# Table setup moved into the projection's block of a graph-attention kernel; first index loads issued first

## The diff under test

`project` only keeps its arguments, and `setup` runs one block that holds both stages. The transfers of the tables are issued by ScalarE instead of SyncE, with their waits in ScalarE's program; the constant fills go from VectorE to GpSimd; the edge transposes reuse the projection's PSUM tiles (`psT`, `psY`). Each part of the table work is put behind one group of the projection: loads behind group 0, conversion and the first table part behind group 21, stores behind 22, the broadcast and the second table part behind 23, transposes, copies and last stores behind 24. In `edges`, the three first index loads come ahead of the loads of the tables and attention weights. Cut to the core:

```diff
-def setup(...):            # a block of its own
+def project_and_set_up(...):
+        def groups(eng, slot, behind={}):
+            slot(0, 0, 0)
+            if 0 in behind:
+                behind[0]()
+            with eng.Fori(1, GROUPS // 2 - 1) as i:
+                slot(2 * i - 1, 1, i - 1)
+                slot(2 * i, 0, i)
+            for g in range(GROUPS - 4, GROUPS):
+                slot(g, g % 2, g // 2)
+                if g in behind:
+                    behind[g]()
...
         # VectorE
+            groups(dve, slot, {GROUPS - 4: block_rows, GROUPS - 2: extra_windows})
         # (block_rows is L171 to L190, extra_windows L191 to L211)
...
         @block.scalar
+            act.dma_start(dst_pad[0:EDGES]..., dst...).then_inc(filled, 16)
+            act.dma_start(src_pad[0:EDGES]..., src...).then_inc(filled, 16)
+            act.wait_ge(made, 4)
+            act.dma_start(dst_pad[EDGES:PADDED]..., far[:]).then_inc(filled, 16)
+            act.dma_start(src_pad[EDGES:PADDED]..., nil[:]).then_inc(filled, 16)
+            act.dma_start(xr_d[NODES:NODES + P, :], zx[:]).then_inc(done, 16)
+            act.dma_start(xr_d[NODES + P:NODES_UP, :], zx[...]).then_inc(done, 16)
+            def load_edges():      # wait for filled; L115 to L119
+            def convert():         # wait for ends_in; L144 to L149
+            def store_rows():      # wait for v >= 8; L121 to L124, L127 to L129
+            def spread_rows():     # wait for wrote; L126
+            def store_turned():
+                for i, (t, p) in enumerate(((turned_i, ps_src), (turned_f, ps_dst))):
+                    act.wait_ge(ends_turned, i + 1)
+                    for b in range(4):
+                        cs = slice(512 * b, min(512 * b + 512, CHUNKS))
+                        act.copy(t[:, cs], p[:, cs]).then_inc(turned_made, 1)
+                    act.wait_ge(turned_made, 4 * i + 4)
+                    act.dma_start((src_t, dst_t)[i][:, :], t[:]).then_inc(turned_out, 16)
+                act.wait_ge(v, 21)
+                # the three table rows, L135 to L137
+            groups(act, slot, {0: load_edges, GROUPS - 4: convert, GROUPS - 3: store_rows, GROUPS - 2: spread_rows, GROUPS - 1: store_turned})
         @block.tensor
+            def turn_edges():
+                pe.wait_ge(xT_made, 2 * GROUPS)
+                for i, p in enumerate((ps_src, ps_dst)):
+                    pe.wait_ge(ends_made, 4)
+                    if i == 1:
+                        pe.wait_ge(biased, T * GROUPS)
+                    for t in range(FULL):
+                        pe.transpose(p[:, P * t:P * t + P], ends_f[:, i, t, :], ident[:])
+                    pe.transpose(p[:, P * FULL:P * FULL + REST], ...).then_inc(ends_turned, 1)
+            groups(pe, slot, {GROUPS - 1: turn_edges})
     # edges, SyncE
-            sp.wait_ge(consts, 4)
-            # tables and attention weights, and the wait for them
             def run(k0, n, extra):
-                for k in range(3):
-                    load_idx(k0 + k, k, extra)
+                if extra:
+                    for k in range(3):
+                        load_idx(k0 + k, k, extra)
...
+            for k in range(3):
+                load_idx(k, k, False)
+            sp.wait_ge(consts, 4)
+            # tables and attention weights, and the wait for them
             run(0, BLOCKS, False)
```

More of the change, by code:

```diff
@@ L63, in give_back, with project, project_and_set_up @@
         self.nc.all_engine_barrier()
+def project(nc, passed, x, Wl, Wr, bl, br, att, xn_d, xl_d, xr_d, st_d):
+    KEPT["projection"] = (x, Wl, Wr, bl, br, att, xn_d, xl_d, st_d)
 def setup(nc, src, dst, src_pad, dst_pad, xr_d, rows_d, tabf_d, tabi_d):
+    with nc.semaphore("passed_first") as passed:
+        project_and_set_up(nc, passed, *KEPT["projection"], src, dst, src_pad, dst_pad, xr_d, rows_d, tabf_d, tabi_d)
+def project_and_set_up(nc, passed, x, Wl, Wr, bl, br, att, xn_d, xl_d, st_d, src, dst, src_pad, dst_pad, xr_d, rows_d, tabf_d, tabi_d):
+    T = 4
+    ROWS = T * P
+    GROUPS = -(-NODES // ROWS)
     sem = Semaphores(nc)
@@ L70, in setup @@
     dst_far = KEPT["dst_far"] = nc.dram_tensor("dst_far", (PADDED,), F32).ap()
+    FULL = CHUNKS // P
+    REST = CHUNKS - FULL * P
+    TAIL = PADDED - EDGES
+    TP = 64
     with ExitStack() as ctx:
         sb = lambda n, s, d=F32: ctx.enter_context(nc.sbuf_tensor(n, s, d))
-        FULL = CHUNKS // P
-        REST = CHUNKS - FULL * P
+        ps = lambda n, s, d=F32: ctx.enter_context(nc.psum_tensor(n, s, d))
+        xb = sb("xb", [P, 2, T, D]); xnb = sb("xnb", [P, 2, T, D]); xT = sb("xT", [P, 2, 2, ROWS])
+        W = sb("W", [P, 2, 2 * D]); bias = sb("bias", [P, 2, D]); att_row = sb("att_row", [P, D]); att_02 = sb("att_02", [P, D])
+        lr = sb("lr", [P, 2, T, 2, XW]); weighted = sb("weighted", [P, T, D])
+        stats = sb("stats", [P, T, 6]); mv = sb("mv", [P, 2, T, 2]); ve = sb("ve", [P, 2, T]); half = sb("half", [P, T]); rstd = sb("rstd", [P, 2, T])
+        ident = sb("ident", [P, P]); ones = sb("ones", [P, P])
+        empty = sb("empty", [P, SW]); empty_made = sem("empty_made"); st_filled = sem("st_filled")
+        psT = ps("psT", [P, 2, 2, 512]); psY = ps("psY", [P, T, 512])
+        consts = sem("consts"); cones = sem("cones"); wload = sem("wload"); att_made = sem("att_made")
+        x_in = [sem("x_in0"), sem("x_in1")]
+        xn_out = [sem("xn_out0"), sem("xn_out1")]
+        lr_out = [sem("lr_out0"), sem("lr_out1")]
+        stats_made = sem("stats_made"); mv_made = sem("mv_made"); ve_made = sem("ve_made"); rstd_made = sem("rstd_made"); xn_made = sem("xn_made")
+        turned = sem("turned"); xT_made = sem("xT_made"); y_made = sem("y_made"); biased = sem("biased"); weighted_made = sem("weighted_made"); lr_made = sem("lr_made")
@@ L80, in setup @@
-        tail = PADDED - EDGES
-        tp = 64
-        far = sb("far", [tp, tail // tp], I32); nil = sb("nil", [tp, tail // tp], I32)
+        far = sb("far", [TP, TAIL // TP], I32); nil = sb("nil", [TP, TAIL // TP], I32)
         zx = sb("zx", [P, XW])
@@ L85, in setup @@
         sp_f = sb("sp_f", [1, BLOCKS]); sp_i = sb("sp_i", [1, BLOCKS], I32); sh_i = sb("sh_i", [1, BLOCKS], I32)
-        rows = sb("rows", [1, 3, BLOCKS]); inc = sb("inc", [1, BLOCKS]); one = sb("one", [1, BLOCKS])
+        tabrows = sb("tabrows", [1, 3, BLOCKS]); inc = sb("inc", [1, BLOCKS]); one = sb("one", [1, BLOCKS])
         bc = sb("bc", [EXTRA, 3, BLOCKS]); m1 = sb("m1", [EXTRA, BLOCKS]); m2 = sb("m2", [EXTRA, BLOCKS]); m3 = sb("m3", [EXTRA, BLOCKS])
@@ L92, in setup, with rows @@
         block = ctx.enter_context(nc.Block())
+        def rows(a, g):
+            at = slice(NODES - ROWS, NODES) if isinstance(g, int) and g == GROUPS - 1 else bass.ds(g * ROWS, ROWS)
+            return a[at, :].rearrange("(q p) c -> p q c", p=P)
+        def groups(eng, slot, behind={}):
[9 more added lines that the diff above has]
+                    behind[g]()
@@ new lines, in project_and_set_up, with _, normed, slot @@
+        is_last = lambda g, n: isinstance(g, int) and g + n >= GROUPS
+        @block.sync
+        def _(sp):
+            for h in range(2):
+                sp.dma_start(W[:, h, 0:D], Wl[h * P:h * P + P, :]).then_inc(wload, 16)
+                sp.dma_start(W[:, h, D:2 * D], Wr[h * P:h * P + P, :]).then_inc(wload, 16)
+            sp.dma_start(xb[:, 0, :, :], rows(x, 0)).then_inc(x_in[0], 16)
+            sp.dma_start(xb[:, 1, :, :], rows(x, 1)).then_inc(x_in[1], 16)
+            for side, b in ((0, bl), (1, br)):
+                sp.dma_start(bias[:, side, :], b[None, :].to_broadcast([P, D])).then_inc(wload, 16)
+            sp.dma_start(att_row[:], att.rearrange("(o h) f -> o (h f)", o=1).to_broadcast([P, D])).then_inc(wload, 16)
+            def normed(g, b, u):
+                sp.wait_ge(xn_made, g + 1)
+                if is_last(g, 1):
+                    sp.wait_ge(xn_out[1 - b], 16 * u)
+                sp.dma_start(rows(xn_d, g), xnb[:, b, :, :]).then_inc(xn_out[b], 16)
+                if not is_last(g, 2):
+                    sp.dma_start(xb[:, b, :, :], rows(x, g + 2)).then_inc(x_in[b], 16)
+            state = lambda q: empty[:].rearrange("p (o c) -> p o c", o=1).to_broadcast([P, q, SW])
+            sp.wait_ge(empty_made, 2)
+            sp.dma_start(st_d[(GROUPS - 1) * ROWS:NODES_UP, :].rearrange("(q p) c -> p q c", p=P), state(NODES_UP // P - (GROUPS - 1) * T)).then_inc(st_filled, 16)
+            normed(0, 0, 0)
+            def slot(g, b, u):
+                if not is_last(g, 1):
+                    sp.dma_start(rows(st_d, g), state(T)).then_inc(st_filled, 16)
+                if not is_last(g, 1):
+                    normed(g + 1, 1 - b, u + b)
+                sp.wait_ge(lr_made, g + 1)
+                if is_last(g, 1):
+                    sp.wait_ge(lr_out[1 - b], 32 * u)
+                sp.dma_start(rows(xl_d, g), lr[:, b, :, 0, :]).then_inc(lr_out[b], 16)
```

(244 more changed lines are left out.)

192 lines of the change are left out of this document (4 added, 188 removed).

## The program it belongs to

```python
xn  = _layernorm(x)
x_l = (xn @ Wl + bl).reshape(N, HEADS, OUT_DIM)
x_r = (xn @ Wr + br).reshape(N, HEADS, OUT_DIM)
s = leaky_relu(x_l[src] + x_r[dst], 0.2)
e = einsum('ehd,hd->eh', s, att)
alpha = softmax of e over the edges of each destination
out = segment_sum(alpha[:, :, None] * x_l[src], dst)
# then bias, residual, layer norm, elu, and the experts
```

## Where the time went without the edit

| what | from, to (us of the span) | length |
|---|---|---|
| projection's block, up to the first transfer of `setup` | 0 to 221.83 | 221.8 us |
| `setup`, up to the first operation of `edges` | 221.83 to 260.40 | 38.6 us |
| VectorE's first table part within `setup` (L179 to L190) | 233.14 to 235.78 | 2.6 us |
| VectorE's second table part (L194 to L211) | 242.81 to 246.95 | 4.1 us |
| ScalarE's conversion and scaling (L145 to L149) | 239.93 to 244.89 | 5.0 us |
| edge lists padded in HBM (L105 issued to L115 issued) | 221.83 to 229.86 | 8.0 us |

### Its profile

The page is one execution under the profiler, slowest core; times in us unless marked ns, Lnnn a source line. Parts: engine busy times, 40 slices in busy tenths (PEclk is TensorE's granted clock), DMA queues, the critical chain, the costliest instruction groups (busy, mean ns, idle before and its releaser), DMA issues. The chain is left out here.

```text
span 3747.9 us, 77017 instructions
## 1 busy us (share of the span) xinstructions
PE 3250.7 (87%) x21109; PEld 2311.9 (62%) x21110; DVE 2582.1 (69%) x7162; ACT 1599.0 (43%) x2907; POOL 2241.6 (60%) x2109
## 2 busy tenths in 40 slices
PE   8937888889888888888898888884999999499998
PEld 4415666666666666666666666662444444288887
DVE  7936877787878788888788788775777777222222
ACT  1114444444444444444444444442666666222222
POOL 4527777777777777777777777760222222244443
PEclk9969999999999999999999999997999999799999
DMA  9965555555655555555555555563555554356664
GB/s 284 337 197 167 175 164 172 165 173 165 174 164 172 165 172 168 173 165 169 169 175 167 175 162 176 166 130 104 176 193 172 190 181 169 112 168 179 180 179 138
DMA packets 409424, 654.12 MB, mean 175 GB/s; under 512 B 110282, under 2 KB 295539, under 8 KB 409181
## 3 DMA queue, kind: packets, MB, share of 16 engines
q1 hardware_dynamic: 307965, 357.22, 30.4%
q0 software_dynamic: 101376, 296.04, 27.9%
HBM read 499.17 MB, written 156.73 MB: 175 GB/s over the span
## 5 line engine op out<-in xcount | busy, mean ns | idle before, releaser
L383 POOL DMA_INDIRECT xl<-xl_d,idx x1584 | 1765.1, 1114 | 491.7 <-issue 482.3
L552 ACT ACTIVATE s<-psz 128x512 f32<-128x512 f32 x792 | 474.7, 599 | 1173.4 <-PE pss L631 636.1
L614 PE MATMUL psz<-hotT,xrp 128*128 128x512 f32 x1584 | 585.2, 451 | 295.6 <-DMA xl<-xl_d,idx 270.0
L641 PE MATMUL psa<-px,hot 128*128 128x264 f32 x3168 | 804.6, 391 | 3.8 <-DVE px L534 3.8
L641 PEld LDWEIGHTS psa<-px,hot 128*128 128x128 f32 x3168 | 562.4, 191 | 73.2 <-DVE px L534 3.9
L614 PEld LDWEIGHTS psz<-hotT,xrp 128*128 128x128 f32 x1584 | 244.5, 195 | 418.8 <-issue 372.2
L616 PE MATMUL psz<-ident,xl 128*128 128x128 f32 x3168 | 494.6, 280 | 0.0
L616 PEld LDWEIGHTS psz<-ident,xl 128*128 128x128 f32 x3168 | 410.2, 145 | 113.2 <-issue 8.4
L534 DVE TENSOR_TENSOR px<-xl,px 128x1536 f32<-128x1536 f32 x264 | 450.8, 1746 | 0.4 <-ACT px L581 0.4
L1566 PE MATMUL x_psy<-wd,x_hT 128*128 x1680 | 399.1, 381 | 0.1
L1566 PEld LDWEIGHTS x_psy<-wd,x_hT 128*128 128x128 f32 x1680 | 304.4, 191 | 32.9 <-issue 0.5
(11 more groups left out here) (244 smaller groups left out, 4796.9 us busy)
## 6 DMA issues: line engine op xcount, KB each, us to landing
dstb<-dst_pad SPq DMA_DIRECT2D x132, 768.0 KB
H_d<-hrow SPq DMA_DIRECT2D x50, 1024.0 KB, 5.1
xl<-xl_d,idx POOLq DMA_INDIRECT x1584
st<-st_d SPq DMA_DIRECT2D x132, 136.0 KB
st_d<-new SPq DMA_DIRECT2D x132, 136.0 KB, 2.7
xrw<-xr_d SPq DMA_DIRECT2D x132, 128.0 KB
n_st<-st_d SPq DMA_DIRECT2D x25, 544.0 KB, 6.0
x_row<-routed_d SPq DMA_DIRECT2D x105, 129.0 KB, 2.9
```

The lines of the kernel that those rows point to most:

```text
L383: pool.indirect_dma_start(xl[:, r, j, :], None, xl_d[:, :], bass.IndirectOffsetOnAxis(idx[:, r, j:j + 1], 0)).then_inc(xl_in[r][j // 4], 16)
L552: act.activation(s[:, h, 512 * g:512 * g + 512], psz[:, n % 3, :], ACT.Relu, scale=0.8).then_inc(s_made, 1)
L614: pe.matmul(psz[:, n % 3, :], xrp[:, r, part, P * h:P * h + P], hotT[:, r, 512 * g:512 * g + 512], start=part == 0, stop=False)
L641: last = pe.matmul(psa[:, 0:HEADS * HS], hot[:, qc, j, :].bitcast(F32), px[:, qc, j, :, :].rearrange("p h f -> p (h f)"), start=j == 0, st ...
```

## Expected

The prediction took the serial stretch before the edge stage, then GpSimd's gathers, to bound the kernel. About 22 us from moving setup (29.9 less 5 and 3) plus 7 from index loads gave 3754 - 29 = 3725 us, between 3711 and 3740.

## Measured

Faster: a run takes 0.62% less time than it did.

| | before | after |
|---|---|---|
| median of five runs each | 3754.09 us | 3732.10 us |
| lowest to highest | 3749.25 to 3763.25 | 3730.55 to 3739.41 |
| profiled execution, its own time | 3749.66 us | 3732.40 us |
| its span in the trace | 3747.9 us | 3730.6 us |

The ratio is 0.9938, with a 95% interval of 0.9920 to 0.9957: between 16 and 30 us of the 3754 are gone, and the medians differ by 22.0. Note that the profiled execution of before, at 3749.66 us, lies near the lowest of its kernel's five runs, while that of the changed kernel lies at its median, so that the two spans differ by only 17.3 us.

The account below looks back on a forecast made before the run.

Parts of the forecast that it names:

- GpSimd's gathers pace the edge stage: Edge stage: 1584 gathers busy 1765.1 us, almost without a wait, so the first one's start sets a later end.
- A tail of 15.7 us: Projection's end to edge block: transposes, copies, stores and closing stay; with no delay the block begins 29.9 us earlier.
- Some 8 us are given back in the projection: Projection: table parts 5 us plus edge-list padding and loading 3 us, which leaves about 22 of 29.9 us.
- The padding and loading of the edge lists: Projection: they collide with its transfers; 3 us, estimated from the 8.0 us that the padding took alone.
- the two parts: Projection: table parts of 2.6 and 4.1 us lie in VectorE's way ahead of the last bias addition; counted as 5 us.
- Index loads issued first save 7 us: Edge block's start: index loads went out 7.5 us after it; issued first they save about 7 us on GpSimd's chain.
- The way to the other side: Projection: full transfer engines stretch 25 groups by over 1 us each, some 30 us; time stays 3755; the same 0.09.

## Afterwards

### Why the prediction was right, with a sum some microseconds too large

The forecast was 3725 us with a range of 3711 to 3740; 3732.1 was measured. **The main cause of the gain is that the serial stretch between the projection and the first gather became shorter:** the first gather starts 26.15 us earlier, 244.44 us against 270.59, and the gathers pace all that follows. Of the 26.15, 18.75 come from setting up the tables within the projection's block, so that 14.4 us behind the last bias addition take the place of 45.5 us, in which a block of 38.6 us lay (31.1 us less, of which 12.35 were lost ahead of that addition), and 7.4 from the index loads in front. Measured once more, the change took 3733.30 us against 3758.51, 25.2 us less; with the index loads put back, so that only the setup was moved, 3737.66 us, a ratio of 0.9922 to 0.9960 to before, clear of 1.

*GpSimd's gathers pace the edge stage, so an earlier first gather is an earlier end.* This held. In six traces (the two kernels, the changed one once more, and three variants of them) the 1584 gathers follow one another with some 0.30 us of issue and no other wait but that for the first indices. The span less the first gather's start and less the gathers' stretch is 1226.9 to 1235.5 us in all of them, while the first gather moved from 270.6 to 241.8.

*A tail of 15.7 us stays behind the last bias addition, so that 29.9 us are to be had at most.* This held to 1.2 us: from that addition's end (227.21) to the edge block (241.65) are 14.4 us. With the 12.35 us that were given back ahead of it, 29.9 - 12.35 + 1.2 = 18.75, the measured lead of the edge block. In the second trace of the change the tail was 14.9 us, and 13.27 were given back.

*Some 8 us are given back in the projection.* **This is the step that was mis-sized:** 12.35 us were. The last bias addition ended at 227.21 us instead of 214.86. The padding and loading of the edge lists, for which the forecast had 3 us, cost 5.95, read at the store of the 22nd group (200.28 against 194.33 us). The first statistics waited for `x` until 12.47 us instead of 7.52, of which 3.69 us were left at the first group's store, and 2.27 more were lost by the third's, with a wait of 1.95 for a store. The first table part cost 2.65, its full length. The second cost 3.75: the broadcast of the rows was issued only behind ScalarE's copy for the last group and took 5.69 us from its issue to the first use, where it had taken 2.71 before, so VectorE stood 2.03 us ahead of 4.1 us of table work, and won some back because the last products then lay ready. The forecast had 5 for the two parts, 6.4 were measured. With the padding transfers issued 13.5 us later the statistics began at 7.39 us and the edge block 2.4 to 3.8 us earlier, and the kernel took 3725.46 us, against 3733.30 for the change beside it, with overlapping intervals: the collision with the first load is shown by that run's trace, not only argued. But the 22nd group was still 3.66 us late there, all of it lost between the first group's store and the third's, so only 2.3 of the 5.95 us hang on the early issue. Just ahead of that wait ScalarE issues the loads of the edge lists (28.40 to 34.62 us in the change); that they cause it was not tested. That the table parts cost what they do is read from the trace alone. The Trainium skill, "DMA: Bandwidth & Descriptors", section "Issuing engines are not separate DMA queues", says that transfers of different issuing engines interleave on the same 16 DMA engines; the traces agree, with the first statistics at 12.47 us beside the padding, and at 7.52 and 7.39 without it.

*Index loads issued first save 7 us.* 7.4 at the first gather: 10.19 us behind the block's start before, 2.79 after. With the index loads alone put first in the kernel before, the median was 3743.59 us against 3758.51, a ratio of 0.9950 to 0.9979; with them put back in the changed kernel it was 3737.66 against 3733.30. The two differences, 14.9 and 4.4, lie on either side of 7.4. The second by itself is within the noise, and the low end of the first, 8, is just over it. In the trace of the first the edge block began 1.71 us earlier too, which these loads do not touch; that rest is not explained.

*The way to the other side: full transfer engines stretch every group by over 1 us.* It did not happen. From the first group's store to the 22nd's 2.3 us were lost in all, by the third group, and in the loop's middle the groups' stores are 7.8 and 8.0 us apart by turns, in both kernels.

With the measured sizes the terms add up to the lead of the first gather, 29.9 - 12.35 + 1.2 + 7.4 = 26.15, and the forecast would have been 3728. The remaining difference to 3732.1 is smaller than what the gathers' own wander makes: their stretch was 2239.9 to 2258.2 us in six traces. The rival explanation is that slower gathers are the price of an earlier start. The traces alone do not settle it: the shortest stretch is of the kernel before with the index loads first, but all four traces with the setup moved (2250.3 to 2258.2) are longer than the two without (2239.9 and 2247.4). The times do. In the second measuring the gains were 25.2, 20.9, 14.9 and 33.1 us (the change, the change with the index loads put back, the kernel before with them first, the change with the padding later), and the first gather's leads in one trace each were 24.9, 17.0, 9.2 and 28.8; every lead lies within the interval of its gain, and no gain there is under its lead. In the first measuring the gain was 22.0 for a lead of 26.15, in an interval of 16 to 30. So an earlier start is not paid back as a whole; that some microseconds of it are, the intervals do not exclude.

### What to carry to other kernels

Work that is moved from a serial block into a busy one does not vanish from the path: count what of it lands ahead of the last operation that the next stage needs, and what a transfer issued at time zero does to the first load. A wait for a small table is worth looking at where a queue that paces the next stage stands behind it: here reordering a few issues moved the first gather by 7.4 us. And before a difference of 10 us in a long stage is explained, see how much that stage differs between executions of one kernel: 7.9 us here.

### What the runs showed of the hardware

Some gathers take longer than others, and for the longest the traces show when. The timeline of the kernel before, late in the edge stage, VectorE's and GpSimd's rows:

```profile
2507.54 3.41 DVE L534 TENSOR_TENSOR px<-xl,px 128x1536 f32<-128x1536 f32 x2
...
2507.68 2.43 POOL L383 DMA_INDIRECT xl<-xl_d,idx  x1 [0.30 <-issue]
...
2510.41 1.36 POOL L383 DMA_INDIRECT xl<-xl_d,idx  x1 [0.30 <-issue]
...
2512.08 0.94 POOL L383 DMA_INDIRECT xl<-xl_d,idx  x1 [0.30 <-issue]
```

In the kernel before, 107 gathers that begin between 300 and 2500 us of the span have no VectorE operation beside them and take 0.94 to 0.95 us; one that begins just after the first of the pair of `px` multiplies takes 2.43. In the same stretch all 128 gathers of 1.8 us or more in the kernel before, and all 129 in the changed one, overlap these multiplies; they come as 1.82 (81 and 77) or 2.43 us (47 and 52), as the two engines happen to meet.

The rows show the pattern: the first multiply takes 1.75 us and ends at 2509.29, the gather that began beside it ends at 2510.11; the second ends at 2510.95, the gather that began beside it, of 1.36 us, at 2511.77. Both end 0.82 us behind the multiply that ran when they began. So it is in every one of the six traces: 260 gathers begin while such a multiply runs, 0.13, 0.74 or 1.20 us into it, give or take 0.02, and each ends 0.81 to 0.83 us behind its end. The multiplies themselves take 1.74 to 1.76 us, also those that begin while a gather runs.

The Trainium skill, "SBUF — State Buffer", section "SBUF: two separate sides", says that of a VectorE operation with two SBUF inputs and a GpSimd operation that reads SBUF the first to start holds a shared port pair for its whole length and the other blocks. The multiplies have two SBUF inputs, and the trace agrees in one direction: what a gather has left to do follows the multiply's end, but no multiply is longer for a gather that began first. No run here took the multiplies away, so the cause is not shown by experiment.

These gathers do not explain the wander of the stretch. In the six traces the 260 are busy for 441.9 to 446.8 us, a difference of 4.9, and the other 1324 for 1315.5 to 1330.5, a difference of 15.0; what sets the latter stays open.
